# Group norm averages: two pairs in one product, one f32r pass on high and low parts

### What is the reference?

```python
h = embed_table[x] @ proj_up.T                         # 32 sequences of 512 tokens, width 192
h = h + attention(layernorm(h))                        # retention, 6 heads, values of 64 channels
h = h + ffn(layernorm(h))                              # 6 class tokens routed, the others a plain MLP

# inside attention, on the heads' outputs, a group norm with one group for each head:
g = concat.transpose(0, 2, 1).reshape(B, H, DV, T)
mean = jnp.mean(g, axis=(2, 3), keepdims=True)
var = jnp.var(g, axis=(2, 3), keepdims=True)
g = (g - mean) / jnp.sqrt(var + 1e-05)
normed = (g.reshape(B, H * DV, T) * gn_weight[None, :, None] + gn_bias[None, :, None]).transpose(0, 2, 1)
return normed * silu(x @ Wg) @ Wo
```

### Which lines change?

The averages of the pairs 0 and 1 are taken in one product, at the place where that of pair 1 stood; pair 2 keeps its own. Each product now is one f32r pass on four columns per pair: VectorE splits the channel sums into a high part (rounded to f32r) and the rest, and adds the two averages behind the product. The constant matrix is cast once in the setup. The product of pair 0 leaves TensorE's order and the ring's list, which is filled up to a multiple of six by an idle place at the middle of the list; that of pair 2 moves behind the first four products with the output weights. `gn_apply` and `gating` of pair 0 move down to those of pair 1, and the turning of the next embeddings goes behind the fourth hidden product.

```diff
+GROUPS = (slice(0, 2), slice(2, NP))
+LAST = len(GROUPS) - 1
-    jobs += [rotary(1, 3), hidden(0), rotary(2, 0), hidden(1), gate(1), gn(0)] + turned[1] + [states[1]]
-    jobs += [hidden(2), rotary(2, 1)] + [("emb_t_ready", 0, 1, NEXT)] + [hidden(3)] + scores[1]
+    jobs += [rotary(1, 3), hidden(0), rotary(2, 0), hidden(1), gate(1)] + turned[1] + [states[1]]
+    jobs += [hidden(2), rotary(2, 1), hidden(3), ("emb_t_ready", 0, 1, NEXT)] + scores[1]
...
             # GpSimd
-            def rsqrt_gn(i, p):
+            def rsqrt_gn(i, g):
+                pool.wait_ge(s_gn, 12 * i + 6 * g + 3)
+                at = GROUPS[g]
+                nc.gpsimd.tensor_tensor(gn_rstd[:, at], gn_ve[:, at], neg_half[:, 0:at.stop - at.start], ALU.pow)\
                     .then_inc(s_gnp, 1)
...
             # ScalarE, body
-                gn_apply(i, 0)
                 gate_tanh(i, 2)
...
                 state_evac(i, 2)
+                gn_apply(i, 0)
+                if has_next:
+                    swap_halves(i + 1, 0, 0)
                 gn_apply(i, 1)
                 if has_next:
-                    swap_halves(i + 1, 0, 0)
                     swap_halves(i + 1, 0, 1)
...
             # TensorE
+            def gn_moments(i, g):
+
+                pe.wait_ge(s_gns2, 10 * i + (6, 10)[g])
+                at = GROUPS[g]
+                o = take(pe, i, "gn_steps", 6 * g)
+                mm(o[:, 0:4 * (at.stop - at.start)], head_mean_r[:, :], gn_sp[:, :, at, :].rearrange("p s a k -> p s (a k)"),
+                   start=True, stop=True).then_inc(s_gnpe, 1)
...
                 project_gate(i, 1)
-                gn_moments(i, 0)
                 turn_keys(i, 1)
...
                 project(i, 2, 1)
+                if has_back:
+                    hidden(b, 3)
                 if has_next:
                     turn_embeddings(i + 1)
-                if has_back:
-                    hidden(b, 3)
...
-                gn_moments(i, 1)
+                gn_moments(i, 0)
...
-                gn_moments(i, 2)
                 out_project(i, 0, (0, 1))
+                gn_moments(i, LAST)
...
             # VectorE
+                if p in (1, NP - 1):
+                    group = GROUPS[p // 2]
+                    dve.wait_ge(s_gns2, at + 1)
+                    split(gn_sp[:, 0, group, :], gn_sp[:, 1, group, :], gn_mv[:, group, :], s_gns2, at + 1)
...
+                V.tensor_copy(gn_lo[:, group, :], o[:, 1, :, :]).then_inc(s_gnl, 1)
+                dve.wait_ge(s_gnl, len(GROUPS) * i + g + 1)
+                V.tensor_tensor(gn_hm[:, group, :], o[:, 0, :, :], gn_lo[:, group, :], ALU.add).then_inc(s_gn, 1)
...
                 rotary(i, 2, 0)
-                head_moments(i, 0)
                 gate_product(i, 1)
...
-                head_factors(i, 0)
                 rotary(i, 2, 1)
...
                 gate_product(i, 2)
-                gating(i, 0)
...
-                head_moments(i, 1)
+                head_moments(i, 0)
...
-                head_factors(i, 1)
+                head_factors(i, 0)
...
                 mask(i, 2)
+                gating(i, 0)
                 gating(i, 1)
```

More of the change, by code:

```diff
@@ L48, in hidden, with gn @@
         return ("hidden_ready", m, NF, BACK)
-    def gn(p):
-        return ("gn_steps", 6 * p, 6 * NP, 0)
+    def gn(g):
+        return ("gn_steps", 6 * g, 6 * len(GROUPS), 0)
     turned = [[("k_t_ready", 2 * p + j, 2 * NP, 0) for j in range(2)] for p in range(NP)]
@@ L59, in ring_jobs @@
     jobs += scores[0] + [gate(0), states[0]] + [("x2_t_ready", c, 2, BACK) for c in range(2)] + [rotary(1, 2), outs[0], sums[1]]
-    jobs += [rotary(1, 3), hidden(0), rotary(2, 0), hidden(1), gate(1), gn(0)] + turned[1] + [states[1]]
-    jobs += [hidden(2), rotary(2, 1)] + [("emb_t_ready", 0, 1, NEXT)] + [hidden(3)] + scores[1]
+    jobs += [rotary(1, 3), hidden(0), rotary(2, 0), hidden(1), gate(1)] + turned[1] + [states[1]]
+    jobs += [hidden(2), rotary(2, 1), hidden(3), ("emb_t_ready", 0, 1, NEXT)] + scores[1]
     jobs += [gate(2)] + [("ln1_steps", 0, 4, NEXT)] + [hidden(4), rotary(2, 2), outs[1], sums[2]]
-    jobs += [hidden(5), rotary(2, 3), ("norm_t_ready", 0, 1, NEXT), gn(1), rotary(0, 0, NEXT)] + turned[2]
-    jobs += [states[2], rotary(0, 1, NEXT)] + scores[2] + [rotary(0, 2, NEXT), rotary(0, 3, NEXT), outs[2], gn(2)]
+    jobs += [hidden(5), rotary(2, 3), ("norm_t_ready", 0, 1, NEXT), gn(0), rotary(0, 0, NEXT)] + turned[2]
+    jobs += [states[2], rotary(0, 1, NEXT)] + scores[2] + [rotary(0, 2, NEXT), rotary(0, 3, NEXT), outs[2], gn(LAST)]
     jobs += [value(0, NEXT), value(1, NEXT)]
@@ L114, in build @@
         head_mean = sb("head_mean", [P, P])
+        head_mean_r = sb("head_mean_r", [P, P], f32r)
         causal = sb("causal", [P, P])
@@ L162, in build @@
         gn_hm = sb("gn_hm", [P, NP, 2])
+        gn_lo = sb("gn_lo", [P, NP, 2])
+        gn_sp = sb("gn_sp", [P, 2, NP, 2], f32r)
         gn_sq = sb("gn_sq", [P, NP])
@@ L205, in build @@
         s_set_dve = sem("setup_steps")
+        s_hm = sem("averaging_matrix_ready")
         s_set_pool = sem("exponents_ready")
@@ L239, in build @@
         s_gnpe = sem("gn_head_sums")
+        s_gnl = sem("gn_low_parts")
         s_gn = sem("gn_steps")
@@ L497, in rsqrt_ln2 @@
                 nc.gpsimd.tensor_tensor(ln2_rstd[:, :], ln2_ve[:, :], neg_half[:, :], ALU.pow).then_inc(s_ln2p, 1)
-            def rsqrt_gn(i, p):
-                pool.wait_ge(s_gn, 18 * i + 6 * p + 3)
-                nc.gpsimd.tensor_tensor(gn_rstd[:, p:p + 1], gn_ve[:, p:p + 1], neg_half[:, 0:1], ALU.pow)\
+            def rsqrt_gn(i, g):
+                pool.wait_ge(s_gn, 12 * i + 6 * g + 3)
+                at = GROUPS[g]
+                nc.gpsimd.tensor_tensor(gn_rstd[:, at], gn_ve[:, at], neg_half[:, 0:at.stop - at.start], ALU.pow)\
                     .then_inc(s_gnp, 1)
@@ L527, in body @@
                 rotate(i, 2, 0)
-                rsqrt_gn(i, 0)
                 rotate(i, 2, 1)
@@ L533, in body @@
                 rotate(i, 2, 3)
-                rsqrt_gn(i, 1)
+                rsqrt_gn(i, 0)
                 if has_next:
@@ L539, in body @@
                     rotate(i + 1, 0, 3)
-                rsqrt_gn(i, 2)
+                rsqrt_gn(i, LAST)
             gather(0)
@@ L642, in gn_apply @@
             def gn_apply(i, m):
-                act.wait_ge(s_gn, 18 * i + 6 * m + 6)
+                act.wait_ge(s_gn, 12 * i + 6)
                 nc.scalar.activation(att[:, m, :], att[:, m, :], ACT.Identity, bias=gn_c[:, m:m + 1],
@@ L701, in body @@
                     gelu(b, 2)
+                if has_back:
+                    gelu(b, 3)
                 if has_next:
                     emb_evac(i + 1)
-                if has_back:
-                    gelu(b, 3)
-                gn_apply(i, 0)
                 gate_tanh(i, 2)
@@ L1081, in _ @@
             pe.wait_ge(s_const, N_CONST)
+            pe.wait_ge(s_hm, 1)
             body(0, False, True)
@@ L1243, in channel_statistics @@
                 V.bn_aggr(gn_mv[:, p, :], gn_st[:, p, :]).then_inc(s_gns2, 1)
-                dve.wait_ge(s_gns2, 2 * (NP * i + p) + 1)
+                at = 10 * i + (1, 3, 7)[p]
+                dve.wait_ge(s_gns2, at)
                 V.scalar_tensor_tensor(gn_mv[:, p, 1:2], gn_mv[:, p, 0:1], gn_mv[:, p, 0:1], gn_mv[:, p, 1:2], ALU.mult, ALU.add)\
                     .then_inc(s_gns2, 1)
[L1248 to L1252, removed]
+                if p in (1, NP - 1):
+                    group = GROUPS[p // 2]
+                    dve.wait_ge(s_gns2, at + 1)
+                    split(gn_sp[:, 0, group, :], gn_sp[:, 1, group, :], gn_mv[:, group, :], s_gns2, at + 1)
@@ new lines, in head_moments @@
+            def head_moments(i, g):
+                group, at = GROUPS[g], 12 * i + 6 * g
+                n = group.stop - group.start
+                dve.wait_ge(s_gnpe, len(GROUPS) * i + g + 1)
+                o = bank_of("gn_steps", 6 * g)[:, 0:4 * n].rearrange("p (s a k) -> p s a k", s=2, a=n)
+                V.tensor_copy(gn_lo[:, group, :], o[:, 1, :, :]).then_inc(s_gnl, 1)
+                dve.wait_ge(s_gnl, len(GROUPS) * i + g + 1)
+                V.tensor_tensor(gn_hm[:, group, :], o[:, 0, :, :], gn_lo[:, group, :], ALU.add).then_inc(s_gn, 1)
@@ L1253, in head_moments @@
                 dve.wait_ge(s_gn, at + 1)
-                V.tensor_tensor(gn_sq[:, one], gn_hm[:, p, 0:1], gn_hm[:, p, 0:1], ALU.mult).then_inc(s_gn, 1)
+                V.tensor_tensor(gn_sq[:, group], gn_hm[:, group, 0], gn_hm[:, group, 0], ALU.mult).then_inc(s_gn, 1)
                 dve.wait_ge(s_gn, at + 2)
-                V.scalar_tensor_tensor(gn_ve[:, one], gn_hm[:, p, 1:2], LN_EPS, gn_sq[:, one], ALU.add, ALU.subtract)\
+                V.scalar_tensor_tensor(gn_ve[:, group], gn_hm[:, group, 1], LN_EPS, gn_sq[:, group], ALU.add, ALU.subtract)\
@@ L1257, in head_moments, with head_factors @@
                     .then_inc(s_gn, 1)
[L1259 to L1263, removed]
```

(15 more changed lines are left out.)

### What did one profiled run look like?

The page is one execution under the profiler, slowest core; times in us unless marked ns, Lnnn a source line. Parts: engine busy times, 40 slices in busy tenths (PEclk is TensorE's granted clock), DMA queues, the critical chain, the costliest instruction groups (busy, mean ns, idle before and its releaser), DMA issues.

```text
span 1705.7 us, 38440 instructions
## 1 busy us (share of the span) xinstructions
PE 1617.2 (95%) x12676; PEld 1439.7 (84%) x12676; DVE 1331.4 (78%) x3105; ACT 888.2 (52%) x1618; POOL 732.7 (43%) x678
## 2 busy tenths in 40 slices
PE   6789999999999999999999999999999999999988
PEld 3678888888898888889888888988888988888877
DVE  3787888878888888787887878878788788787852
ACT  3455555555555555555455555555555555555533
POOL 1544444444443444444354444444444444444310
PEclk9899999999999999999999999999999999999999
DMA  8000000000000000000000000000000000000042
GB/s 219 5 4 13 12 9 12 8 8 12 12 12 9 8 12 8 12 12 11 11 8 12 9 12 12 9 12 8 8 12 12 12 9 8 12 9 12 10 124 82
DMA packets 45092, 34.40 MB, mean 20 GB/s; under 512 B 10320, under 2 KB 40976, under 8 KB 44880
## 3 DMA queue, kind: packets, MB, share of 16 engines
q1 hardware_dynamic: 40976, 29.94, 6.3%
q0 software_dynamic: 4096, 4.20, 1.4%
HBM read 21.24 MB, written 12.88 MB: 20 GB/s over the span
## 4 chain that ended last, share of the span: by engine, by line
PE 75%; DVE 15%; issue 5%; ACT 4%; DMA 1%; POOL 0%; DVEq 0%; ACTq 0%; POOLq 0%
PE resid L959 12%; PE ring L895 10%; PE resid L926 7%; PE ring L947 5%; PE ring L876 4%; PE ring L907 4%; PE ring L864 3%; PE ring L831 3%; PE ring L949 3%; DVE rot_c L1202 3%; PE ring L832 3%; DVE rot_s L1203 2%; PE ring L911 2%; DVE gn_st L1241 2%; ACT rot_s L624 2%
## 5 line engine op out<-in xcount | busy, mean ns | idle before, releaser
L514 POOL TENSOR_TENSOR q_t<-rot_c,rot_s 128x512 f32<-128x512 f32 x192 | 244.4, 1273 | 281.2 <-DVE rot_s L1203 277.3
L514 POOL TENSOR_TENSOR kr<-rot_c,rot_s 128x512 f32<-128x512 f32 x192 | 243.6, 1275 | 228.5 <-DVE rot_s L1198 183.4
L959 PE MATMUL resid<-fc,hid 128*128 128x192 f32 x1536 | 279.4, 331 | 0.7 <-ACT hid L674 0.4
L959 PEld LDWEIGHTS resid<-fc,hid 128*128 128x128 f32 x1536 | 248.6, 190 | 18.0 <-ACT hid L674 9.8
L895 PE MATMUL ring<-q_t,k_t 128*128 128x128 f32 x1536 | 192.0, 279 | 0.9 <-DVE rot_s L1198 0.9
L895 PEld LDWEIGHTS ring<-q_t,k_t 128*128 128x128 f32 x1536 | 183.0, 193 | 9.4 <-issue 6.5
L623 ACT ACTIVATE rot_s<-ring 64x512 f32<-64x512 f32 x192 | 114.0, 594 | 138.0 <-PE ring L832 135.8
L614 ACT ACTIVATE k_t<-ring 128x512 f32<-128x512 f32 x192 | 104.6, 596 | 151.3 <-PE ring L864 151.3
L674 ACT ACTIVATE hid<-ring,fc_b 128x512 f32<-128x512 f32 x192 | 131.9, 687 | 97.5 <-PE ring L949 95.9
L947 PE MATMUL ring<-x_t,fc_hi 128*128 128x512 f32 x576 | 176.8, 415 | 1.4 <-DVE x_t L1293 1.4
L1202 DVE TENSOR_TENSOR rot_c<-ring,cos_q 128x512 f32<-128x512 f32 x192 | 131.5, 685 | 50.5 <-ACT rot_s L624 50.5
(11 more groups left out here) (157 smaller groups left out, 3484.3 us busy)
## 6 DMA issues: line engine op xcount, KB each, us to landing
out<-res SPq DMA_DIRECT2D x32, 192.0 KB, 2.0
out<-res SPq DMA_DIRECT2D x32, 96.0 KB
out<-res SPq DMA_DIRECT2D x32, 91.5 KB
emb<-in_table,ids POOLq DMA_INDIRECT x128
sin_q<-in_sin_t SPq DMA_DIRECT2D x6, 256.0 KB, 7.4
sin_k<-in_sin_t SPq DMA_DIRECT2D x3, 512.0 KB, 6.7
sin_k<-in_ain_t SPq DMA_DIRECT2D x4, 384.0 KB, 5.4
sin_q<-in_ain_t SPq DMA_DIRECT2D x4, 384.0 KB, 6.5
```

Of the source, the lines that this page charges most:

```text
L514: nc.gpsimd.tensor_tensor(o, rot_c[:, n % 3, :], rot_s[:, n % 3, :], ALU.add).then_inc(s_rot, 1)
L959: last = mm(hb[t // 2][:, (t % 2) * D:(t % 2 + 1) * D], hid[:, m, t * P:(t + 1) * P], fc2[:, m, :], start=False, stop=m == NF - 1, skip_gr ...
```

### What were the times without the change?

| | before |
|---|---|
| time, median of 3 runs | 1709.29 us (1708.9 to 1709.87) |
| the profiled execution, its time and its span | 1707.57 us, 1705.7 us |
| TensorE matmul busy | 1617.2 us (95%), 12676 instructions |
| VectorE busy | 1331.4 us (78%), 3105 instructions |
| ScalarE busy | 888.2 us (52%) |
| GpSimd busy | 732.7 us (43%) |
| mean granted TensorE clock | 0.993 of full speed |
| chain that ended last | TensorE 75%, VectorE 15%, issue 5%, ScalarE 4%, DMA 1% |
| idle of TensorE before the averaging product, ended by VectorE's statistics | 46.9 us, 64 times of 96 products |

### What happened to the run time?

New time over old: 1.0051, so slower.

| | before | changed |
|---|---|---|
| time, median | 1709.22 us (1707.24 to 1709.87, 5 runs) | 1716.76 us (1715.64 to 1722.02, 5 runs) |
| ratio to before | | 1.0051, 95% interval 1.0035 to 1.0067 |
| span of the profiled execution | 1705.7 us | 1714.8 us |
| mean granted TensorE clock | 0.993 | 0.990 |
| one turn of the loop, start to start of the same product | 50.10 us | 50.37 us |

A forecast was written before the change was run, and what follows sets the result against it. Bound by TensorE's order of work, with stretches standing still for VectorE. Winning 0.65 us per turn, less about 0.3 us at its end, nets about 0.35 us in some 31 turns, 11 us: 1698 us, 1680 to 1714 us 8 times in 10.

The forecast's parts named there:

- what the end of the turn gives back: End of turn: sums of pair 2 about 0.4 us later, split adds 0.4 us; after hiding, TensorE waits about 0.3 us.
- The 0.4 us for the split: End of turn: splitting the channel sums into high part and rest adds 0.4 us for pair 2.
- Where TensorE would wait: End of turn: four output products moved ahead hide the delay; without their 0.76 us TensorE waits about 0.3 us for gated pair 2.
- The middle of the turn: From pair 0's averaging place to the product for pairs 0 and 1: together 0.65 us won per turn.
- The later place of the embeddings' transposes: Middle of the turn: placing these transposes later saves about 0.2 us more.
- The saved pass: The averaging product for pairs 0 and 1 loses one pass, about 0.15 us.
- The load of VectorE: VectorE's work over the loop: both lists of small instructions are equally long, so its load stays.
- The way to the other side: VectorE holds TensorE mid-turn, nothing gained; later third pair costs 0.4 us a turn: 1721 us; slower by over 0.2%: 0.20.

### Why was the prediction wrong?

The prediction was 1698 us, faster, with 0.65 us won in the middle of each turn and 0.3 us given back at its end. The measured kernel is slower, 1716.76 us against 1709.22 us.

**Main cause.** VectorE's last rotary multiplication of a turn (`rot_s`, both inputs in SBUF) now begins inside an addition of GpSimd and is held by it: it takes 1.38 us in place of 0.69 us, and the sums of the third pair, with them the averaging product and the rest of the turn, come late. The moved gating of pair 0 (its multiplication with the gate, 0.69 us) brings the two together. It stands ahead of the last two query rotations, so that the first of them and GpSimd's addition for it (1.28 us) come 0.84 us later; the second had waited for ScalarE anyway, with VectorE idle for 0.60 us, and comes only 0.15 us later. In the kernel before it began when 0.14 us of the addition were left and took its usual 0.69 us; in the changed kernel it begins 0.44 us after the addition's start, with 0.84 us left. Two runs show it. With only GpSimd's two additions moved behind that stretch, and VectorE's list unchanged, the changed kernel took 1689.4 us, 25 to 27 us less, and 0.88 us of each turn went at that place alone. With only the gating of pair 0 and its ScalarE step moved in the old kernel, that became slower by 25.7 us, 1733.11 us.

**The step that failed: what the end of the turn gives back.** The prediction took the gating for 0.69 us against 0.60 us of idle time, added waiting for ScalarE, and had the channel sums of pair 2 come 0.4 us later, and 0.4 us more with the split (VectorE's division of the sums into a rounded high part and the rest). They came 1.24 us later (6.00 us against 4.76 us behind the last rotary product): 0.15 us for the gating in its new place, 0.39 us for the split, and 0.70 us for the held multiplication, for which the sum has no term. It took every VectorE instruction at its usual length and left out that one of them would meet GpSimd. The gating itself cost less than predicted. The 0.4 us for the split was right: its two instructions end 0.39 us after the channel sums (850.58 against 850.19), and with float32 averages again, the split and the addition behind the product left out, the changed kernel won 0.28 to 0.35 us a turn, at 1705.95 us.

**Where TensorE would wait.** The prediction expected the four output products moved ahead (0.76 us) to hide the delay before the averaging product, and a wait of 0.3 us before the last output products, for the gated third pair. Instead TensorE idled 0.90 us before the averaging product (0.30 us before the change) and waited once more before a residual product, which needs the bank that VectorE's result still reads; the stretch up to that product became 0.48 us longer. That second loss is not the collision's: it stayed whole when the additions were moved, and went down by 0.19 us without the split and its addition. For the rest the likely reason, not tried alone, is that the four output products which had stood between are now ahead of the averaging product. No idle time was left before the last output products, since the gated pair was ready at 854.29 and they began at 854.52. The loss at the end is 1.0 us a turn, not 0.3 us. Less the 0.70 us of the held multiplication about 0.3 us would be left, an estimate from these stretches; that this is the predicted size is luck, since it arises at another product. With the additions moved, which also shortens the small multiplication of the channel sums by 0.17 us (0.39 to 0.22 us), the loss was 0.13 us.

**The middle of the turn.** Here the mechanism and nearly the size were right. The prediction said that of the 0.89 us of idle time and 0.38 us of the first averaging product only 0.3 us would be won, because the hidden product takes the bank that VectorE frees last; that stretch is 0.30 us shorter, and TensorE idles 0.78 us before the hidden product, for VectorE's reading. The later place of the embeddings' transposes was put at 0.2 us; that stretch became 0.34 us shorter. The saved pass was put at 0.15 us, and its stretch became 0.08 us shorter. Together 0.72 us against 0.65 us predicted. The three were read from the traces and not tried one by one.

**The load of VectorE.** The prediction said that the lists of small instructions are equally long, so that VectorE's load stays. The count did stay (3105 before, 3106 after), but the busy time rose by 35 us. The multiplications of `rot_s` account for 21 us of it (192 instructions, 153.9 us in place of 132.7 us), and the conversion of the embeddings to f32r for 13 us (32 instructions, 37.8 us in place of 25.1 us).

```profile
L1213 DVE TENSOR_TENSOR rot_s<-rot_s,sin_q 128x512 f32<-128x512 f32 x192 | 153.9, 802 | 0.0
...
L1150 DVE CAST emb_split<-emb 128x256 fp32r<-128x256 f32 x32 | 37.8, 1180 | 2.5 <-DMA emb<-in_table,ids 2.5
```

These are groups of the changed kernel (line, engine, work, count, busy us, mean ns of one). The conversion of the embeddings, which VectorE now reaches at another moment of GpSimd's work, is another such case, with a single input in SBUF: its median length rose from 0.81 to 1.25 us. In the middle turn before it started 0.64 us after the start of an addition of GpSimd (817.68 and 817.04); in that of the changed kernel it started 0.19 us after it (872.19 and 872.00) and ended 0.15 us after the addition (873.44 and 873.29). No loss shows there: the transposes that need it were placed later, and their stretch became shorter.

**The way to the other side.** The prediction named as the strongest way to a slower kernel a middle in which nothing is won and an end that costs 0.4 us a turn, 1721 us. The sign and nearly the time were met, but by another way: the middle won 0.72 us and the end lost 1.0 us. That 1721 us lies so near is luck.

### What carries over to other kernels?

Idle time of an engine is not free space: what is put into it also shifts the instructions behind it against the other engines. Before work is moved into a gap of VectorE, look at what GpSimd runs in the microsecond behind the gap, and whether a VectorE instruction that works on SBUF alone will then start while GpSimd is at work. A held instruction shows in the profile as busy time, not as a wait, so compare the longest with the median length of a line (1.42 against 0.68 us for `rot_s` here); and if the neighbour's result is not needed at once, move the neighbour: here that was worth 25 to 27 us.

### What did the runs show of the hardware?

An addition of GpSimd on 128x512 float32 holds a multiplication of VectorE with both inputs in SBUF that starts after it. In the three kernels where it does so each turn (the changed one, the one without the split and the one with the gating alone moved) 33 of 192 such multiplications took over 1 us, mostly 1.38 us in place of 0.68 us, and every one of them ended 0.55 us after the addition's end. The hold costs nothing where little of the addition is left: in the kernel before the same multiplication began in 30 turns with 0.13 to 0.14 us left, ended 0.55 us after the addition as well, and took 0.68 to 0.69 us. So that kernel stood just at the edge.

Multiplications with one input in PSUM were not held. In the kernel before `rot_c` began in 30 turns with over 0.3 us of an addition left (one at 842.82, in an addition from 842.29 to 843.56) and took at most 0.69 us; in the changed kernel the multiplication `rot_s<-ring,sin_k` began 33 times with over 0.3 us left and took at most 0.68 us. The multiplication of the channel sums on 128x1 was held: it took 0.39 us and ended at 850.19, as an addition ended (848.90 + 1.27 = 850.17), and 0.22 us where no addition ran beside it.

The Trainium skill says in "SBUF — State Buffer", section "SBUF: two separate sides", that VectorE and GpSimd share a pair of ports as "an exclusive lock, not a bandwidth split", for VectorE instructions with two SBUF inputs (against a GpSimd instruction that reads SBUF) among others, and that the one that starts first keeps it for its whole length. The traces agree for the multiplications, by the constant 0.55 us from the addition's end to that of the held one; that GpSimd is held in turn is shown by no row here, its 384 additions of this kind took at most 1.34 us in the changed kernel.
